# A graph network's dense part: a second-step bias moved from a TensorE product to a POOL tile that VectorE adds

## The chip, the cores and the metric

The kernel runs on one core of a Trainium2 chip. The metric is the device time of one execution in microseconds, as the median of several runs. Beside it stands one profiled execution with its trace, and all durations below come from that.

## The reference

A layer of a graph network on 50000 nodes of 128 features and 12500 edges: a fourth-order Runge-Kutta step between two graph convolutions, then a residual sum and a layer norm.

```
def _gcn_conv(x, W, b, src, dst, dinv):
    h = x @ W
    ... agg = segment_sum(h[src] * norm) + dinv*dinv*h
    return agg + b
x = l2norm(gcn(x, W1, b1))
def f(z):  return gcn(l2norm(gcn(z, Wf1, bf1)), Wf2, bf2) + z
k1 = f(x); k2 = f(x + 0.5*k1); k3 = f(x + 0.5*k2); k4 = f(x + k3)
x = x + (k1 + 2*k2 + 2*k3 + k4)/6
out = layernorm(x_in + gcn(x, W2, b2))
```

Most nodes have no edge. For them each convolution is a plain product with a bias, and they are worked in a dense part. Nodes with edges are worked again in an edge part, which gathers rows.

## The kernel before

After a setup block comes the dense part (lines 384 to 931), then the edge part (from line 948).

The dense part walks over the 50000 rows in 40 iterations (the last overlaps) of 1280 rows: 5 lanes (`LANES`) of two groups (`G`) of 128 rows. Each lane's tile goes through 6 steps (`STEPS`). Step s = 0 multiplies x by W1; s = 1 multiplies x by the product of W1 and Wf1 and gives U1; s = 2, 3, 4 multiply the last normalised direction; s = 5 forms the output row. Weights and data are split in a high and a low half, so that each product is three matmuls (`three_products`, line 126). The bias of a step enters the same PSUM tile `MB[l]` by one more product, a matrix of ones and zeros times a row held in high and low parts (`bias_y` L604, `bias_r` L610, `bias_d` L616, `bias_p` L623), with 512 columns.

The order of work is written out by hand. `ORDER` has 30 slots per iteration, one (step, lane) each; the lanes are shifted by `OFF = (0, 1, 2, 4, 5)` columns of 5 slots, so a lane's next step comes 5 slots on. Each engine runs its own queue over these slots, shifted against the others (`position` in each block):

- TensorE: transposes of the slot ahead (L583 to L593, by the helper's line 133), then the products of this one (L604 to L629).
- ScalarE: the high half `HI` (L653) or `XH` (L651) from the transposed tile `TB`, the sums of squares (L668), their roots (L672), the output rows `Y` (L690).
- VectorE: `hidden` (U1 in L728 for s = 1, U in L734 for s = 2 to 4, R in L741 and L746 for s = 5), then the low half `LO` (L717) or `XL` (L714), then the variance (L780, L785, L788), then `scale`: the clamped root (L756), its reciprocal (L762; `S0[l]`, a column of the tile `xt`, for s = 0, `S[l]` for the others) and for s = 4 the sum WS (L768).
- POOL: `directions` at two slots behind (L830: WO or WE is U times S, for s = 1, 2, 3) and `sums` (L839, L843: WS). A step's W is what TensorE transposes for the lane's next step.

In iterations 1 to 10 POOL has the function `set_rows` besides: at even slots from 2 to 20 a scatter (L863) and a gather (L867) by indirect DMA, and at slot 29 two tensor operations (L875, L877) and two DMAs (L883). In iterations 11 to 20 `get_rows` issues one indirect DMA (L895) at each of those slots. In the others POOL has neither.

For s = 1 the bias product L610 puts `bias_r` (the row `g1_bc`, b1 times Wf1) into PSUM, and L728 forms U1 = MB times S0 plus the row `bf1_bc`. `wait_apart` (line 140) is a wait with an increment of a counter behind it. SP's queue holds the loads and stores of whole tiles.

Of the kernel before, what the change touches and what calls it, by code (L numbers as in the profile page):

```python
# [5 lines left out]
def bass_gnn_rk4_resnorm(  # L6
# [28 lines left out]
    ALU = mybir.AluOpType  # L35
# [3 lines left out]
    P = 128  # L39
# [49 lines left out]
    with ctx:  # L89
# [311 lines left out]
        with ExitStack() as c:  # L401
# [54 lines left out]
            stats_done = lane_sems("stats_done")  # L456
            y_done = lane_sems("y_done")
            w_done = lane_sems("w_done")
            ws_done = lane_sems("ws_done")
            staged = sem("staged", c)  # L460
            scattered = sem("scattered", c)
            slot_x_in = sem("slot_x_in", c)
            slot_scaled = sem("slot_scaled", c)
            slot_out = sem("slot_out", c)
            row_in = sem("row_in", c)
            row_taken = sem("row_taken", c)

            block = c.enter_context(nc.Block())
# [104 lines left out]
            @block.tensor  # L573
            def _(pe):
                def transposes(i, k):
                    if slot(i, k) is None:
                        return
                    s, l, n = slot(i, k)
                    if s == 1:
                        return  # L580
                    if s == 0:
                        pe.wait_ge(x_in[l], count(n, 16, 16))
                        for g in range(G):  # L583
                            mm = transpose(turn(k)[:, g * P:(g + 1) * P], xt[:, l, g, 0:D])
                    else:
                        if s == 5:
                            pe.wait_ge(ws_done[l], count(n, 3, 3))
                        else:
                            pe.wait_ge(w_done[l], count(n, 3, s - 1))
                        of = (WO, WE, WO, WS)[s - 2][l]  # L590
                        for g in range(G):
                            for b in range(KB):
                                mm = transpose(turn(k)[:, (b * G + g) * P:(b * G + g + 1) * P], of[:, g, b * P:(b + 1) * P])  # L593
                    mm.then_inc(transposed[l], 1)

                def products(i, k):
                    if slot(i, k) is None:
                        return
                    s, l, n = slot(i, k)
                    flat = "p g h -> p (g h)"  # L600
                    if s == 0:
                        pe.wait_ge(low[l], count(n, 5, 1))
                        wait(pe, res_done[l], count(n, 2, 0))
                        nc.tensor.matmul(MB[l][:, :], ones_of[0][:, :], bias_y[:, :, :].rearrange(flat), start=True, stop=False)  # L604
                        for g in range(G):
                            mm = three_products(MB[l][:, g * H:(g + 1) * H], lambda b: XH[l][:, g, :], lambda b: XL[l][:, g, :],
                                                w1, 1, False, g == G - 1)
                    elif s == 1:
                        pe.wait_ge(squared[l], count(n, 5, 1))
                        nc.tensor.matmul(MB[l][:, :], ones_of[0][:, :], bias_r[:, :, :].rearrange(flat), start=True, stop=False)  # L610
                        for g in range(G):
                            mm = three_products(MB[l][:, g * H:(g + 1) * H], lambda b: XH[l][:, g, :], lambda b: XL[l][:, g, :],
                                                a1w, 1, False, g == G - 1)
                    elif s < 5:
                        pe.wait_ge(low[l], count(n, 5, s))
                        nc.tensor.matmul(MB[l][:, :], ones_of[s - 2][:, :], bias_d[:, :, :].rearrange(flat), start=s == 2, stop=False,  # L616
                                         skip_group_check=s > 2)
                        for g in range(G):
                            mm = three_products(MB[l][:, g * H:(g + 1) * H], lambda b: HI[l][:, b, g, :],
                                                lambda b: LO[l][:, b, g, :], (nw1, nw2, nw)[s - 2], KB, False, g == G - 1, s > 2)  # L620
                    else:
                        pe.wait_ge(low[l], count(n, 5, 5))
                        nc.tensor.matmul(MB[l][:, :], ones_of[0][:, :], bias_p[:, :, :, :].rearrange("p a g d -> p (a g d)"),  # L623
                                         start=True, stop=False)
                        for g in range(G):
                            three_products(MB[l][:, (G + g) * D:(G + g + 1) * D], lambda b: XH[l][:, g, :],
                                           lambda b: XL[l][:, g, :], gw, 1, False, False)
                        for g in range(G):
                            mm = three_products(MB[l][:, g * D:(g + 1) * D], lambda b: HI[l][:, b, g, :],  # L629
                                                lambda b: LO[l][:, b, g, :], fw, KB, False, g == G - 1)  # L630
                    mm.then_inc(product[l], 1)

                def position(i, k):
                    if isinstance(i, int) and (i, k) == (0, 0):
                        transposes(0, 0)
                    transposes(i, k + 1)
                    products(i, k)

                passes(pe, position)
# [65 lines left out]
            def _(dve):  # L705
# [14 lines left out]
                def hidden(i, k):  # L720
                    if slot(i, k) is None:
                        return
                    s, l, n = slot(i, k)
                    if s == 1:
                        dve.wait_ge(product[l], count(n, 6, 2))
                        dve.wait_ge(s_done[l], count(n, 10, 2))
                        for g in range(G):
                            ins = nc.vector.scalar_tensor_tensor(  # L728
                                out=U1[l][:, g, :], in0=MB[l][:, g * H:(g + 1) * H], scalar=S0[l][:, g:g + 1], in1=bf1_bc[:, :],
                                op0=ALU.mult, op1=ALU.add)  # L730
                        ins.then_inc(u_done[l], 1)
                    elif 2 <= s <= 4:
                        dve.wait_ge(product[l], count(n, 6, s + 1))
                        nc.vector.scalar_tensor_tensor(  # L734
                            out=U[l][:, :, :], in0=U1[l][:, :, :], scalar=(3.0, 7.0, 11.0)[s - 2],
                            in1=MB[l][:, :].rearrange("p (g h) -> p g h", g=G), op0=ALU.mult, op1=ALU.add).then_inc(u_done[l], 1)
                    elif s == 5:
                        dve.wait_ge(product[l], count(n, 6, 6))
                        wait(dve, y_done[l], count(n, 1, 0))
                        for g in range(G):  # L740
                            ins = nc.vector.scalar_tensor_tensor(  # L741
                                out=R[l][:, g, :], in0=MB[l][:, (G + g) * D:(G + g + 1) * D], scalar=S0[l][:, g:g + 1],
                                in1=xt[:, l, g, 0:D], op0=ALU.mult, op1=ALU.add)
                        ins.then_inc(res_done[l], 1)
                        dve.wait_ge(res_done[l], count(n, 2, 1))
                        nc.vector.tensor_tensor(R[l][:, :, :], MB[l][:, 0:G * D].rearrange("p (g d) -> p g d", g=G), R[l][:, :, :],  # L746
                                                ALU.add).then_inc(res_done[l], 1)
# [66 lines left out]
            def _(pool):  # L814
# [18 lines left out]
                def sums(i, k):  # L833
                    if slot(i, k) is None:
                        return
                    s, l, n = slot(i, k)
                    if s == 2:
                        pool.wait_ge(w_done[l], count(n, 3, 2))
                        nc.gpsimd.tensor_tensor(WS[l][:, :, :], WO[l][:, :, :], WE[l][:, :, :], ALU.add).then_inc(ws_done[l], 1)  # L839
                    elif s == 3:  # L840
                        pool.wait_ge(w_done[l], count(n, 3, 3))
                        pool.wait_ge(ws_done[l], count(n, 3, 1))
                        nc.gpsimd.tensor_tensor(WS[l][:, :, :], WS[l][:, :, :], WO[l][:, :, :], ALU.add).then_inc(ws_done[l], 1)  # L843
# [89 lines left out]
        with nc.Block() as block:  # L933

            @block.gpsimd
            def _(pool):
# [2 lines left out]
                             row_taken):  # L939
                    pool.sem_clear(done)  # L940
                for lane in (x_in, t0_out, wo_out, we_out, y_out, transposed, product, high, low, squared,
                             root_done, s_done, u_done, res_done, stats_done, y_done, w_done, ws_done):
                    for done in lane:
                        pool.sem_clear(done)

# [767 lines left out]
```

## Time and profile before

| what | value |
|---|---|
| median of 3 runs | 5423.94 us (5422.45 to 5427.23) |
| profiled execution | 5429.06 us |
| its span, first to last instruction | 5427.2 us |
| TensorE busy | 4295.5 us |
| VectorE busy | 3470.3 us |
| ScalarE busy | 2950.9 us |
| POOL busy | 2904.9 us |
| mean granted clock of TensorE | 0.916 |

The span is the time that the trace covers, and the execution's own time lies 1.9 us above it. Busy time is the sum of an engine's instructions. TensorE's matmuls are pipelined, so their durations overlap. The engines abbreviate as PE (matmuls), PEld (TensorE's weight loads), DVE (VectorE), ACT (ScalarE), POOL and SP.

### The profile page before, as it was taken

The numbers are of one execution on the slowest core, as the hardware profiler recorded it, in microseconds if no ns is written. First come the engines' busy times: TensorE is split into PE (matmuls) and PEld (weight loads), VectorE is DVE, ScalarE is ACT, GpSimd is POOL, SyncE is SP. The second block draws the span as 40 slices with busy tenths as digits, with TensorE's granted clock in tenths as the row PEclk, the third lists the DMA queues.
The fourth block names the chain that finished last, engine by engine and source line by source line (L and its number), as shares of the span: only waits on it lengthen the run. The fifth ranks groups of instructions, "written<-read, shape, count | busy, mean of one in ns | idle before, by whom it ended". The sixth has DMA issues, their size and how long they took to land. (4 is left out here: it accounts for less than half of the span.)

```text
span 5427.2 us, 110597 instructions
## 1 busy us (share of the span) xinstructions
PE 4295.5 (79%) x26759; PEld 3655.8 (67%) x26759; DVE 3470.3 (64%) x10623; ACT 2950.9 (54%) x10502; POOL 2904.9 (54%) x2842
## 2 busy tenths in 40 slices
PE   5888888888888888888884767678887776555876
PEld 4777777777788888888884556547646654554466
DVE  5666766777777777777773656537636544556466
ACT  3555555666666666666662754456666564333633
POOL 2767776555544444444442444356464446555677
PEclk8999999999999999999996976699999888887999
DMA  2444443222222222222233333355565555444633
GB/s 62 123 110 121 122 119 111 105 104 106 105 107 107 108 107 107 109 107 109 107 110 112 70 78 106 108 174 163 148 192 163 156 162 165 140 137 131 189 105 90
DMA packets 555584, 658.48 MB, mean 121 GB/s; under 512 B 66274, under 2 KB 417685, under 8 KB 555348
## 3 DMA queue, kind: packets, MB, share of 16 engines
q1 hardware_dynamic: 494356, 513.16, 27.9%
q0 software_dynamic: 61120, 144.14, 11.6%
q8 instruction: 36, 0.59, 0.0%
q14 instruction: 72, 0.59, 0.0%
HBM read 256.14 MB, written 401.74 MB: 121 GB/s over the span
## 5 line engine op out<-in xcount | busy, mean ns | idle before, releaser
L668 ACT ACTIVATE square<-U 128x256 f32<-128x256 f32 x1600 | 652.8, 410 | 508.8 <-DVE U L734 402.8
L830 POOL TENSOR_TENSOR WO<-U,S 128x512 f32<-128x512 f32 x400 | 415.6, 1042 | 912.1 <-DVE S L762 830.2
L1248 PE MATMUL AB<-CR,M 128*128 128x256 f32 (+1 forms) x2000 | 684.2, 427 | 192.1 <-ACT CR L1345 183.0
L717 DVE TENSOR_TENSOR LO<-TB,HI 128x512 fp32r<-128x512 f32 x800 | 552.2, 690 | 417.6 <-ACT HI L653 411.6
L1243 PE MATMUL AB<-GA,SM 128*128 128x256 f32 (+1 forms) x2000 | 650.5, 412 | 210.4 <-DMA GA<-table_w,src_row 61.2
L653 ACT CAST HI<-TB 128x512 fp32r<-128x512 f32 x800 | 461.6, 577 | 580.9 <-PE TB L133 580.6
L1179 POOL DMA_INDIRECT GA<-table_w,src_row x600 | 590.3, 984 | 316.3 <-issue 190.5
L1523 DVE TENSOR_TENSOR WB<-AB,ZT 128x512 f32<-128x512 f32 (+1 forms) x500 | 318.5, 637 | 622.3 <-ACT CR L1345 618.6
L126 PE MATMUL MB<-nw_hi,LO 128*128 128x256 f32 x2400 | 689.5, 287 | 0.0
L126 PE MATMUL MB<-nw_lo,HI 128*128 128x256 f32 x2400 | 688.6, 287 | 0.0
L126 PE MATMUL MB<-nw_hi,HI 128*128 128x256 f32 x2400 | 687.8, 287 | 0.0
L1248 PEld LDWEIGHTS AB<-CR,M 128*128 128x128 f32 x2000 | 354.3, 212 | 424.1 <-ACT CR L1345 406.2
L1243 PEld LDWEIGHTS AB<-GA,SM 128*128 128x128 f32 x2000 | 388.8, 220 | 300.2 <-issue 172.2
L1345 ACT COPY CR<-AB 1x256 f32<-1x256 f32 (+1 forms) x1000 | 331.8, 332 | 392.0 <-PE AB L1248 391.7
L126 PEld LDWEIGHTS MB<-nw_lo,HI 128*128 128x128 f32 x2400 | 465.8, 194 | 28.9
L734 DVE SCALAR_TENSOR_TENSOR U<-U,MB 128x512 f32<-128x512 f32 x600 | 409.4, 683 | 92.0 <-PE MB L126 86.5
L126 PEld LDWEIGHTS MB<-nw_hi,LO 128*128 128x128 f32 x2400 | 467.6, 195 | 0.0
L126 PEld LDWEIGHTS MB<-nw_hi,HI 128*128 128x128 f32 x2400 | 465.6, 194 | 0.0
L126 PE MATMUL MB<-nw_hi,EL 128*128 128x256 f32 x600 | 234.8, 391 | 265.2 <-DMA RW<-row_dram 248.7
L830 POOL TENSOR_TENSOR WE<-U,S 128x512 f32<-128x512 f32 x200 | 208.6, 1043 | 318.8 <-DVE S L762 317.7
L1185 POOL TENSOR_SCALAR M<-seg_bc 1x256 f32<-1x256 bf16 x200 | 176.8, 884 | 322.3 <-PE AB L1248 320.5
L126 PEld LDWEIGHTS MB<-nw_hi,EL 128*128 128x128 f32 x600 | 132.1, 220 | 298.9 <-issue 177.8
(310 smaller groups left out, 12854.3 us busy)
## 6 DMA issues: line engine op xcount, KB each, us to landing
table_w<-WO SPq DMA_DIRECT2D x400, 256.0 KB, 2.0
table_w<-ZT SPq DMA_DIRECT2D x300, 256.0 KB
B<-table_w SPq DMA_DIRECT2D x300, 256.0 KB, 5.0
table_w<-WE SPq DMA_DIRECT2D x200, 256.0 KB, 2.0
table_ws<-WS SPq DMA_DIRECT2D x200, 256.0 KB, 2.0
table_x<-xt SPq DMA_DIRECT2D x200, 132.0 KB, 1.8
xt<-in_x_dram SPq DMA_DIRECT2D x200, 128.0 KB, 2.3
out_dram<-Y SPq DMA_DIRECT2D x200, 128.0 KB, 1.7
```

Of the source, the lines that this page charges most:

```text
L126: mm = nc.tensor.matmul(out_, part(b), w_[:, b, :] if blocks > 1 else w_[:, :], start=start and m == 0, stop=stop and m == len(terms) - 1, ...
L653: nc.scalar.copy(HI[l][:, :, :, :], turn(k)[:, :].rearrange("p (b g r) -> p b g r", b=KB, g=G)).then_inc(high[l], 1)
L668: sq = nc.scalar.activation(square[l][:, g, :], of, ACT.Square, scale=SHRINK_OF[s], accum_out=norm2[l][:, g:g + 1])
L717: nc.vector.tensor_tensor(LO[l][:, :, :, :], turn(k)[:, :].rearrange("p (b g r) -> p b g r", b=KB, g=G), HI[l][:, :, :, :].bitcast(fp32), ...
L734: nc.vector.scalar_tensor_tensor(out=U[l][:, :, :], in0=U1[l][:, :, :], scalar=(3.0, 7.0, 11.0)[s - 2], in1=MB[l][:, :].rearrange("p (g h) ...
L830: nc.gpsimd.tensor_tensor(to[:, :, :], of[:, :, :], S[l][:, :].unsqueeze(2).to_broadcast([P, G, H]), ALU.mult).then_inc(w_done[l], 1)
L1179: pool.indirect_dma_start(out=GA[r][:, g, 0:width(s)], out_offset=None, in_=table_, in_offset=bass.IndirectOffsetOnAxis(ap=rows_[:, u * G ...
L1185: nc.gpsimd.tensor_scalar(M0[p][0:1, :, :].rearrange("a g p -> a (g p)"), seg_bc[0:1, u * (G * P):(u + 1) * (G * P)], 0.0, None, ALU.is_eq ...
L1243: nc.tensor.matmul(AB[v % 2][:, g, 0:w], SM[v % 2][:, g, :], GA[v][:, g, 0:w], start=True, stop=False)
L1248: nc.tensor.matmul(AB[p][:, g, 0:w], M0[p][:, g, :], CR[1 - g][:, 0:w], start=False, stop=True).then_inc(summed, 1)
L1345: nc.scalar.copy(CR[g][0:1, 0:w], AB[p][0:1, g, 0:w]).then_inc(carried, 1)
L1523: nc.vector.tensor_tensor(WB[r][:, :, 0:w], AB[p][:, :, 0:w], ZT[:, bass.ds(u * G, G), 0:w], ALU.add).then_inc(own_added, 1)
```

## The change

The bias product of s = 1 is gone from TensorE's queue. POOL makes the tile `U[l]` = `g1_bc` times `S0[l]` plus `bf1_bc` by two tensor operations of 128x512 when the lane is at s = 0, under a new counter `g_done`. VectorE's sum for U1 takes this tile as its third operand in place of the row `bf1_bc`, and waits for it. `U[l]` is otherwise written at s = 2 to 4 only. Some counters are opened for the whole kernel and not for the dense part alone.

```
@@ TensorE, products, s == 1
                         pe.wait_ge(squared[l], count(n, 5, 1))
-                        nc.tensor.matmul(MB[l][:, :], ones_of[0][:, :], bias_r[:, :, :].rearrange(flat), start=True, stop=False)
                         for g in range(G):
                             mm = three_products(MB[l][:, g * H:(g + 1) * H], lambda b: XH[l][:, g, :], lambda b: XL[l][:, g, :],
-                                                a1w, 1, False, g == G - 1)
+                                                a1w, 1, True)
@@ VectorE, hidden, s == 1
                         dve.wait_ge(s_done[l], count(n, 10, 2))
+                        dve.sem_inc(waited, 1)
+                        dve.wait_ge(g_done[l], count(n, 2, 2))
                         for g in range(G):
                             ins = nc.vector.scalar_tensor_tensor(
-                                out=U1[l][:, g, :], in0=MB[l][:, g * H:(g + 1) * H], scalar=S0[l][:, g:g + 1], in1=bf1_bc[:, :],
+                                out=U1[l][:, g, :], in0=MB[l][:, g * H:(g + 1) * H], scalar=S0[l][:, g:g + 1], in1=U[l][:, g, :],
                                 op0=ALU.mult, op1=ALU.add)
@@ POOL, sums
-                    if s == 2:
+                    if s == 0:
+                        wait_apart(pool, s_done[l], count(n, 10, 2))
+                        wait_apart(pool, ws_done[l], count(n, 3, 0))
+                        nc.gpsimd.tensor_tensor(U[l][:, :, :], g1_bc[:, :].unsqueeze(1).to_broadcast([P, G, H]),
+                                                S0[l].unsqueeze(2).to_broadcast([P, G, H]), ALU.mult).then_inc(g_done[l], 1)
+                        wait_apart(pool, g_done[l], count(n, 2, 1))
+                        nc.gpsimd.tensor_tensor(U[l][:, :, :], U[l][:, :, :], bf1_bc[:, :].unsqueeze(1).to_broadcast([P, G, H]),
+                                                ALU.add).then_inc(g_done[l], 1)
+                    elif s == 2:
```

## Rows read from the trace of the kernel before

**Rows 1.** The page, busy us and share of the span, by engine.
```profile
PE 4295.5 (79%) x26759; PEld 3655.8 (67%) x26759; DVE 3470.3 (64%) x10623; ACT 2950.9 (54%) x10502; POOL 2904.9 (54%) x2842
```
**Rows 2.** Stretches: limits and length in us, busy us (instructions), granted clock, DMA.
```profile
107.80:887.00 779.20, 647.35 (x4500) 588.46 (x4500) 536.21 (x1602) 424.35 (x1652) 559.47 (x520) 0.93 0.42 118
887.00:1579.60 692.60, 613.10 (x4500) 551.22 (x4501) 499.01 (x1602) 424.79 (x1653) 382.75 (x370) 0.99 0.29 106
1579.60:2722.00 1142.40, 1023.58 (x7650) 927.27 (x7650) 846.94 (x2718) 723.05 (x2804) 479.88 (x425) 1.00 0.29 107
```
**Rows 3.** Groups of instructions from 107.8 to 887: busy, mean ns | idle before.
```profile
L843 POOL TENSOR_TENSOR WS<-WS,WO 128x512 f32<-128x512 f32 x50 | 63.8, 1276 | 4.1
...
L788 DVE TENSOR_SCALAR var<-mv 128x2 f32<-128x2 f32 x50 | 48.1, 962 | 1.7
```
**Rows 4.** The same view of TensorE from 107.8 to 2722.
```profile
L610 PE MATMUL MB<-bias_r,ones_of 128*128 128x512 f32 x185 | 85.4, 462 | 0.0
```
**Rows 5.** TensorE in order of time: start, us, what, idle time before and releaser.
```profile
1925.73 0.48 PE L610 MATMUL MB<-bias_r,ones_of 128*128 128x512 f32 x1
1926.06 0.28 PE L126 MATMUL MB<-a1w_hi,XL 128*128 128x256 f32 x1
...
1927.53 0.66 PE L133 MATMUL TB<-ident,WS 128*128 128x128 f32 x4 [0.59 <-DVE WS L768]
1928.94 0.50 PE L604 MATMUL MB<-bias_y,ones_of 128*128 128x512 f32 x1 [0.76 <-DVE XL L714]
```
**Rows 6.** POOL in order of time, one iteration of the first stretch.
```profile
434.54 1.03 POOL L830 TENSOR_TENSOR WE<-U,S 128x512 f32<-128x512 f32 x1 [4.09 <-DVE S L762]
...
442.92 0.97 POOL L867 DMA_INDIRECT slot_x<-in_x_dram,own_idx  x1 [0.30 <-issue]
444.19 1.00 POOL L863 DMA_INDIRECT node_row<-row_val,at_idx  x1 [0.30 <-issue]
...
453.72 1.05 POOL L830 TENSOR_TENSOR WE<-U,S 128x512 f32<-128x512 f32 x1
...
463.01 1.03 POOL L830 TENSOR_TENSOR WO<-U,S 128x512 f32<-128x512 f32 x1 [0.79 <-issue]
...
470.46 1.06 POOL L830 TENSOR_TENSOR WE<-U,S 128x512 f32<-128x512 f32 x1
...
483.16 1.04 POOL L830 TENSOR_TENSOR WO<-U,S 128x512 f32<-128x512 f32 x1 [6.84 <-DVE S L762]
...
487.85 2.40 POOL L875 TENSOR_TENSOR slot_xs<-slot_x,dinv 128x1320 f32<-128x1320 f32 x1
490.20 2.96 POOL L877 TENSOR_TENSOR slot_xr<-slot_x,b_bc 128x1280 f32<-128x1280 f32 x1
...
499.12 1.03 POOL L830 TENSOR_TENSOR WO<-U,S 128x512 f32<-128x512 f32 x1 [3.13 <-issue]
...
507.25 0.98 POOL L867 DMA_INDIRECT slot_x<-in_x_dram,own_idx  x1 [0.30 <-issue]
```
**Rows 7.** VectorE in order of time, same iteration.
```profile
488.02 0.17 DVE L762 RECIPROCAL xt<-clamped 128x2 f32<-128x2 f32 x1
...
490.69 2.51 DVE L788 TENSOR_SCALAR var<-mv 128x2 f32<-128x2 f32 x1
```
**Rows 8.** POOL and VectorE in order of time, second stretch.
```profile
1118.06 0.96 POOL L895 DMA_INDIRECT row_val<-node_row,at_idx  x1 [0.30 <-issue]
1118.76 0.17 DVE L762 RECIPROCAL xt<-clamped 128x2 f32<-128x2 f32 x1
...
1121.62 1.04 POOL L830 TENSOR_TENSOR WO<-U,S 128x512 f32<-128x512 f32 x1 [2.61 <-DVE S L762]
```
**Rows 9.** POOL and VectorE in order of time, third stretch.
```profile
1936.56 0.25 DVE L785 BATCH_NORM_AGGREGATE mv<-stats 128x2 f32<-128x6 f32 x2 [0.15 <-DVE stats L780]
...
1937.11 0.17 DVE L762 RECIPROCAL xt<-clamped 128x2 f32<-128x2 f32 x1
...
1939.97 1.04 POOL L830 TENSOR_TENSOR WO<-U,S 128x512 f32<-128x512 f32 x1 [5.18 <-DVE S L762]
```

More of the change, by code:

```diff
@@ L458, in bass_gnn_rk4_resnorm @@
             w_done = lane_sems("w_done")
+            g_done = lane_sems("g_done")
             ws_done = lane_sems("ws_done")
             staged = sem("staged", c)
-            scattered = sem("scattered", c)
-            slot_x_in = sem("slot_x_in", c)
+            scattered = sem("scattered")
+            slot_x_in = sem("slot_x_in")
             slot_scaled = sem("slot_scaled", c)
-            slot_out = sem("slot_out", c)
-            row_in = sem("row_in", c)
+            slot_out = sem("slot_out")
+            row_in = sem("row_in")
             row_taken = sem("row_taken", c)
@@ L941, in _ @@
                 for lane in (x_in, t0_out, wo_out, we_out, y_out, transposed, product, high, low, squared,
-                             root_done, s_done, u_done, res_done, stats_done, y_done, w_done, ws_done):
+                             root_done, s_done, u_done, res_done, stats_done, y_done, w_done, g_done, ws_done):
                     for done in lane:
```

## Prediction

> **What bounds the kernel now.** I read the page's busy shares first, then the stretches, then the groups of instructions, then two engines' queues in order of time. The busy shares [rows 1] put TensorE first with 79% and POOL at 54%, but that is a mean over stages with different limits. The change touches only the dense part, so I cut this part by what POOL does besides [rows 2]. One iteration of the dense loop issues 450 matmuls and transposes (5 lanes of 90), so the counts x4500, x4500 and x7650 are 10, 10 and 17 iterations. The first ten (POOL also builds the edge rows) take 77.9 us each with POOL busy for 55.9 us. The next ten (POOL gathers one index column at a time) take 69.3 us with 38.3. The last seventeen (POOL has only its own tensor work) take 67.2 us with 28.2. The lanes do the same arithmetic in all three, so TensorE's rate cannot set the first stretch: what is longer there by 10.7 us per iteration is POOL's queue. The reader is to see that the stretch in which the change adds POOL work to a full POOL is a quarter of the dense part's iterations.
>
> Is TensorE the limit in the other stretches? The bias product has no idle time ahead of it in 185 instances [rows 4], and that alone would look like a saturated engine. In order of time [rows 5] it is otherwise: the products of the second step come early, and behind them TensorE waits 0.59 us for VectorE's WS and then 0.76 us for VectorE's XL. What sets the pace is the ring from product to VectorE to ScalarE to VectorE to POOL to transpose, and the step s = 1 lies in it with time to spare: no wait of any engine ends with it.
>
> **What it removes.** 200 products of 512 columns (5 lanes, 40 iterations). The profile says 462 ns for each, but durations overlap: from start to start the product of rows 5 takes 1926.06 - 1925.73 = 0.33 us, and where the weights were loaded ahead 0.24 us. This is 5 x 0.24 to 0.33 = 1.2 to 1.65 us of TensorE per iteration, 48 to 66 us in all. It stands directly ahead of the waits of rows 5 (1.35 us together, for VectorE), so TensorE comes to the same wait earlier and I cost the gain at nothing. The cover is VectorE's serial work; if it were gone the gain would be those 48 to 66 us. That bound is kept for a rival.
>
> **What it adds on POOL.** Two tensor operations of 128x512 per lane and iteration. The first reads a row broadcast over the groups times a scalar column broadcast along the row; the nearest row is L830 (tensor times S), 1.03 to 1.04 us [rows 6]. The second adds a broadcast row to a full tile; the nearest row is L843, 1276 ns [rows 3]. The broadcast form over groups is also that of slot_xr, 2.96 us for 1280 elements, or 1.18 for 512, so 1.18 to 1.28; I take 1.28 because the plain sum has the same size. The second waits for the first on POOL itself: between WO and WS that wait costs 0.1 us. So a pair is 1.04 + 0.10 + 1.28 = 2.4 us, 12 us per iteration, plus 0.3 us from the moment S0 is written to the start where POOL has nothing to do (estimate: a WO with three such waits in front starts 0.35 to 0.5 us behind its S). Bounds: 2.2 us (1.0 + 1.18) to 2.9 us (both held by 0.3).
>
> **Where POOL's 12 us fall, first stretch.** POOL runs one queue, and the pairs come two slots behind each s = 0 step. I replay one iteration [rows 6, 7].
> Pair 1 comes behind the gather L867 that ends at 443.9; its S0 is written then, so it runs 444.1 to 446.5. The next scatter L863 goes from 444.19 to 446.65, and what follows, to the WE of 453.72, waited for nothing and starts 2.5 us later. Pair 2 comes before the last pair of indirect DMAs of this run: plus 2.3. The WO at 463.01 had waited 0.79 us, so it starts at 467.1, plus 4.0; the WE at 470.46 is plus 3.9. A little behind it POOL becomes idle (6.84 us, ahead of the WO at 483.16) and everyone else's work starts from that WE through the transposes, so all are 3.9 late.
> Pair 3 waits for the S0 of 488.02 to 488.19, now 492.1: it runs 492.4 to 494.9. Behind it in the queue stand slot_xs, slot_xr and their two DMAs, 8.1 us from 487.85 to 496.0 (the WO at 499.12 less its 3.13 us of idle time). They now end at 503.1. That WO loses its spare time: 503.1, plus 4.0.
> Pairs 4 and 5 fall between that WO and the last indirect DMA (ends 508.2), a run of 9.1 us: 503.1 + 9.1 + 4.8 = 517.0. The WE that began the replay at 434.54 comes again at 434.54 + 77.9 = 512.4. The wait ahead of it (4 us) is used up, and it is 4.6 late, with the small gaps 4.8.
> So 4.8 us per iteration of the 12 come through, 48 us in ten. VectorE's L788 comes into it: at 490.69 it took 2.51 us, because slot_xr held it [rows 7]; now slot_xr runs later and L788 meets only the end of pair 3, about 2 us less. But the queue behind pair 3 is POOL's own, so POOL's 503.1 stays and the 2 us are lost again in the wait for WO. Bounds of this term: 2.5 us (only pair 1) to 12 us (no cover).
>
> **Second stretch.** The indirect DMA L895 of 1118.06 stands behind pair 1, whose S0 is written at 1118.93 [rows 8]: pair 1119.3 to 1121.7, DMA to 1122.8, and the WO that started at 1121.62 starts 1.2 us late. Its 2.6 us of idle time hide half the pair. Pair 2 lies in the same kind of run with idle time behind it, and I give it 0.2. The other three meet idle time: 31 of 69.3 us are free on POOL [rows 2]. So 1.4 us per iteration, 14 in ten; 0 to 5 as bounds.
>
> **Third stretch.** S0 is written at 1937.28, the pair ends at 1940.05, and WO stood at 1939.97 behind 5.18 us of idle time [rows 9]: 0.1 us, and 39 of 67.2 us are free on POOL. VectorE's queue gets one more wait and increment ahead of the U1 sum; L785, which has such a pair ahead of it, shows 0.15 us of idle time [rows 9], and I take 0.08 for each of two lanes in five as on the path (0 to 0.75 for five). Together 0.25 us, 4 us in seventeen. Below nothing: 1.4 us gained if TensorE counts. Behind VectorE's wait for the pair stand the next LO and S; the narrowest case is pair 5 against the U1 five slots on, with 0.7 us left in the first stretch.
>
> **Clock.** In the first stretch the granted clock is 0.93, elsewhere in the dense part 0.99 to 1.00 [rows 2], between the levels of 2.4 and 1.2 GHz, and this is the stretch where TensorE waits for POOL. It will wait longer. If the mean fell from 0.93 to 0.90, some 20 us of TensorE's work on the path (estimate, a quarter of the iteration) would take 0.6 us more; I take 0.3 per iteration, 3 in all, and keep 17 for the range.
>
> **Sum.** 48 + 14 + 4 + 3 = 69 us. The profiled execution is 5429.06 us (span 5427.2): 5498. The median of the runs is 5.1 us lower (5423.94), so 5493 is the predicted time.
>
> VectorE against POOL: L788, a sum on 2 elements per row, took 2.51 us and ended with slot_xr, and it averages 962 ns in the first stretch [rows 3, 7]. The Trainium skill, "GPSIMD Engine Reference", Key points, says that POOL shares its SBUF interfaces with VectorE and contends with instructions in a two-port mode or with two SBUF inputs. The row shows the first half; by the rule each L788 that meets one of the new operations would be held up to that operation's end.
>
> **Rivals.**
> A, other side: TensorE's issue time does set the pace in the second and third stretches and half the pairs in the first hide. For it: 60 of 67 us busy [rows 2] and no idle time at L610. Against it: rows 5. 5 x 0.28 = 1.4 us for each of 39 iterations is 55 us, 5369 with nothing lost on POOL. With 48 lost it would be 5417. The point from which it decides is a first-stretch iteration longer by less than 3.9 us (39 x 1.4 / 10 = 5.5, less the 1.6 of the other terms); below it the kernel is faster.
> B: a pair at the head of POOL's queue waits for its S0 and holds the indirect DMAs and the W of other lanes, and the stretch after it does not catch up: 7.5 us in the first, 4 in the second stretch, 115 + 7 = 122, so 5546. For it: S0 arrives just as POOL reaches pair 1. Against: in the replay this wait is 0.2 us for pair 1 and 0.3 for pair 3.
> C: VectorE's L788 is held by one new operation per iteration on the path, 1.28 us in 37 iterations, 47 us on top: 5541. Against it: in program order L788 stands ahead of the S0 that starts a pair, so most pairs begin when it is done.
> D: POOL's idle time swallows the pairs in the first stretch too: 15 us or less, 5424 to 5439. Against it: POOL's run from 434.54 to 463.01 shows one idle piece, the last 0.79 us.
>
> **Chances.** Forecast 0.62 (its own range 5465 to 5525); A 0.12, B 0.09, C 0.06, D 0.11. The range takes in B and C and D: 5430 to 5548, about 0.83. A change of 0.2% (11 us) can be told from none. Faster 0.12 (A), same 0.07 (two thirds of D), slower 0.81.
>
> **What would show it.** Stretches: 82.7, 70.7 and 67.4 us per iteration, POOL busy 12 us more in each (68, 50, 40). WO after the scatter-run four us later against the WE that opens it; slot_xs behind a pair; L788 in the first stretch shorter than 962 ns. TensorE's idle time ahead of L604 grown by what L610 gave. I am wrong if the third stretch is shorter than 66.5 us per iteration (TensorE counted), or the first longer by more than 7 or less than 3.

## The result and the profile after

| | us |
|---|---|
| before, median of 4 runs | 5425.58 (5422.45 to 5433.95) |
| after, median of 4 runs | 5534.92 (5519.21 to 5538.52) |
| ratio | 1.0193, 95% interval 1.0171 to 1.0216 |

The change makes the kernel slower by 109 us, where the prediction had 69. The profiled execution of after has a span of 5535.1 us. The stretches of the dense part, same view and columns as [rows 2], with limits moved to the same iterations:

```profile
110.90:947.20 836.30, 667.61 (x4450) 611.54 (x4450) 558.30 (x1602) 428.65 (x1651) 674.77 (x620) 0.89 0.40 109
947.20:1667.70 720.50, 600.07 (x4450) 538.62 (x4450) 517.55 (x1601) 425.49 (x1651) 501.33 (x471) 1.00 0.28 102
1667.70:2827.00 1159.30, 1023.26 (x7565) 928.98 (x7565) 865.47 (x2720) 722.85 (x2805) 677.19 (x595) 0.98 0.29 106
```

TensorE issues 445 instead of 450 in an iteration. POOL is busy for 67.5, 50.1 and 39.8 us instead of 55.9, 38.3 and 28.2. The iterations take 83.6, 72.05 and 68.2 us, against 77.9, 69.3 and 67.2 before: 5.7, 2.8 and 1.0 us more, which is 57 + 28 + 17 = 102 us in 37 iterations; the part ahead of these stretches gives 3.1 more, and the part behind them 2.9. The first iteration of the second stretch is longer than the others (76.4 us; the other nine take 71.6), as it is before (72.5 and 68.9). VectorE is busy longer too (second stretch 517.6 against 499.0 us), although it has the same instructions. Where, the groups of instructions show. First stretch (columns as in [rows 3]):

```profile
L770 DVE SCALAR_TENSOR_TENSOR WS<-U,S,WS 128x256 f32<-128x256 f32 x100 | 80.5, 845 | 8.7 <-DVE S L764 8.7
L845 POOL TENSOR_TENSOR U<-U,bf_bc 128x512 f32<-128x512 f32 x50 | 64.1, 1281 | 8.9 <-POOL U L842 8.9
L842 POOL TENSOR_TENSOR U<-g_bc,xt 128x512 f32<-128x512 f32 x50 | 52.4, 1049 | 19.6 <-DVE xt L764 18.3 <-issue 0.7
L790 DVE TENSOR_SCALAR var<-mv 128x2 f32<-128x2 f32 x50 | 14.3, 286 | 1.7
```

Second stretch of after, and the same sum in the kernel before:

```profile
L770 DVE SCALAR_TENSOR_TENSOR WS<-U,S,WS 128x256 f32<-128x256 f32 x100 | 55.1, 591 | 8.8 <-DVE S L764 8.8
```

```profile
L768 DVE SCALAR_TENSOR_TENSOR WS<-U,S,WS 128x256 f32<-128x256 f32 x100 | 44.0, 482 | 9.0 <-DVE S L762 9.0
```

The new pair costs what was worked out: 1.05, 0.18 between, 1.28. VectorE's variance instruction (L788 before, L790 now) fell from 962 to 286 ns, as forecast. But the WS sum (L768 before, L770 now), which the prediction didn't touch, rose from 482 to 845 ns in the first and 591 in the second stretch. In order of time in the second stretch, POOL and then VectorE:

```profile
1059.23 0.98 POOL L905 DMA_INDIRECT row_val<-node_row,at_idx  x1
1060.24 1.05 POOL L842 TENSOR_TENSOR U<-g_bc,xt 128x512 f32<-128x512 f32 x1
1061.47 1.29 POOL L845 TENSOR_TENSOR U<-U,bf_bc 128x512 f32<-128x512 f32 x1 [0.18 <-POOL U L842]
1062.90 0.99 POOL L905 DMA_INDIRECT row_val<-node_row,at_idx  x1
...
1061.57 1.86 DVE L770 SCALAR_TENSOR_TENSOR WS<-U,S,WS 128x256 f32<-128x256 f32 x2 [0.16 <-DVE S L764]
1063.36 0.67 DVE L736 SCALAR_TENSOR_TENSOR U<-U,MB 128x512 f32<-128x512 f32 x1
```

Two WS sums take 0.88 us when nothing disturbs them. Here they took 1.86, and they started 0.1 us after POOL's add and ended after it (1062.76). In the kernel before, none of the 370 WS sums of the three stretches starts while a tensor operation runs on POOL, so its trace shows 482 ns everywhere. In the kernel after, 91 of them do. That such a sum, once started, ends only behind POOL's operation is called the hold below.

The first stretch, POOL in order of time; it answers to [rows 6], 111.65 us later at the first row:

```profile
546.19 1.04 POOL L832 TENSOR_TENSOR WE<-U,S 128x512 f32<-128x512 f32 x1 [1.31 <-DVE S L764]
...
555.70 1.04 POOL L842 TENSOR_TENSOR U<-g_bc,xt 128x512 f32<-128x512 f32 x1
556.92 1.29 POOL L845 TENSOR_TENSOR U<-U,bf_bc 128x512 f32<-128x512 f32 x1 [0.18 <-POOL U L842]
558.37 1.01 POOL L873 DMA_INDIRECT node_row<-row_val,at_idx  x1 [0.15 <-issue]
...
567.90 1.06 POOL L832 TENSOR_TENSOR WE<-U,S 128x512 f32<-128x512 f32 x1
...
578.75 1.06 POOL L832 TENSOR_TENSOR WO<-U,S 128x512 f32<-128x512 f32 x1
...
585.99 1.05 POOL L832 TENSOR_TENSOR WE<-U,S 128x512 f32<-128x512 f32 x1
...
597.83 1.04 POOL L832 TENSOR_TENSOR WO<-U,S 128x512 f32<-128x512 f32 x1 [5.99 <-DVE S L764]
...
605.59 2.40 POOL L885 TENSOR_TENSOR slot_xs<-slot_x,dinv 128x1320 f32<-128x1320 f32 x1
607.95 2.93 POOL L887 TENSOR_TENSOR slot_xr<-slot_x,b_bc 128x1280 f32<-128x1280 f32 x1
...
613.71 1.07 POOL L832 TENSOR_TENSOR WO<-U,S 128x512 f32<-128x512 f32 x1
```

Counted from the WE that opens the run, the WE of 453.72 stood at 19.2 and stands at 21.7; the WO of 463.01 at 28.5 and now 32.6 with its wait gone; the WE of 470.46 at 35.9 and now 39.8; the WO of 499.12 at 64.6 and now 67.5, its 3.13 us of idle time gone too. The replay of the prediction gave 21.7, 32.6 and 39.8 for the first three. It put slot_xs at 60.4 and the WO behind it at 68.6; here they start at 59.4 and 67.5. The difference comes from the long wait in the middle: the WO of 483.16 stood at 48.6 and stands at 51.6, so it is 3.0 us later and not 3.9. The WE that opens the run keeps 1.31 us of idle time, where the replay had used it all up. In the ten iterations of this stretch its wait is between 0.01 and 1.31 us, against 4 to 6.5 before.

### The profile page after: what moved, and what is told of

The parts are those of the page before. It is cut to its first block and busy times, and to the rows that moved or that the text cites. A ratio compares the mean times of both kernels' runs of the same rounds, so it can differ in the third digit from the quotient of the medians.

```text
span 5535.1 us, 111437 instructions
## 1 busy us (share of the span) xinstructions
PE 4306.9 (78%) x26559; PEld 3673.3 (66%) x26559; DVE 3534.5 (64%) x10623; ACT 2954.2 (53%) x10502; POOL 3368.4 (61%) x3242
## 5 line engine op out<-in xcount | busy, mean ns | idle before, releaser
L736 DVE SCALAR_TENSOR_TENSOR U<-U,MB 128x512 f32<-128x512 f32 x600 | 409.0, 682 | 67.2 <-PE MB L126 57.9
L133 PE MATMUL TB<-ident,WO 128*128 128x128 f32 x1600 | 270.3, 295 | 119.0 <-POOL WO L832 117.6
```

The lines of the kernel that those rows point to most:

```text
L133: return nc.tensor.transpose(out_, in_, ident[:, :])
L736: nc.vector.scalar_tensor_tensor(out=U[l][:, :, :], in0=U1[l][:, :, :], scalar=(3.0, 7.0, 11.0)[s - 2], in1=MB[l][:, :].rearrange("p (g h) ...
```

## The experiments

All ratios are against the kernel before, run on the same chip. Its own median there was 5411.97 us for the pair alone, the full change again, the full change without the hold, and the full change with the product kept. It was 5420.29 us for the pair without the hold, the product gone, the wait alone and the variance instruction gone, and 5419.63 us for the product doubled and the three kernels with spread rows. Differences in us are between medians.

### POOL's pair alone

```
+            PG = [sb(f"PG{l}", [P, G, H], fp32, c) for l in range(LANES)]
+                    if s == 0:
+                        ... tensor_tensor(PG[l], g1_bc, S0[l], ALU.mult); tensor_tensor(PG[l], PG[l], bf1_bc, ALU.add)
```

> The kernel before with POOL's pair of operations alone: it writes a tile that nobody reads, the bias product stays, and VectorE has no new wait. Theory P (POOL's work costs all: the pair delays what stands behind it in POOL's queue, and VectorE's WS sum is held until POOL's operation ends): 85 to 100% of the 109 us of the full change, 5518 to 5535. The WS sum averages over 0.7 us in the first stretch, 0.48 before. Theory W (the new dependency costs: VectorE's U1 sum waits for the pair, the next LO and S behind it): the pair on a tile of its own costs only what my sum gave, 60 us or less. Theory C (the removed product costs, as TensorE does less and gets a lower clock): third stretch at a granted clock of 1.00 here and 67.4 us per iteration, against 0.98 and 68.2 in the full change.

Measured: 5502.55 us, ratio 1.0159 (1.0142 to 1.0176), 91 us more:

```profile
110.00:939.90 829.90, 662.08 (x4500) 603.57 (x4501) 560.15 (x1601) 427.91 (x1653) 675.40 (x620) 0.91 0.39 110
939.90:1658.90 719.00, 611.85 (x4500) 548.05 (x4500) 514.91 (x1601) 425.68 (x1651) 501.06 (x471) 1.00 0.29 103
1658.90:2808.40 1149.50, 1023.66 (x7650) 927.28 (x7650) 861.57 (x2721) 723.45 (x2807) 677.18 (x595) 1.00 0.29 107
```

These are iterations of 83.0, 71.9 and 67.6 us. The WS sum averages 852 ns in the first stretch. So POOL's work alone, read by nobody, is four fifths of the loss of the full change on this chip (114 us). Theory P had forecast 85 to 100%, and its range of 5518 to 5535 missed. Theory W, with 60 us or less for the pair, falls too. 24 us are left for the rest of the change.

### The pair alone, and the hold taken away

```
-  scalar_tensor_tensor(out=WS[l][:, g, :], in0=U[l][:, g, :], scalar=S[l]..., in1=WS[l][:, g, :], ...)
+  scalar_tensor_tensor(out=WS[l][:, g, :], in0=MB[l][:, g * H:(g + 1) * H], scalar=S[l]..., in1=WS[l][:, g, :], ...)
```

> POOL's pair alone on a tile of its own, and the WS sum takes its first operand from PSUM (what WS adds up is changed), so the hold of VectorE is gone and only POOL's queue is longer. My prediction's sum should then hold: 82.7, 70.7 and 67.3 us per iteration, about 60 to 68 us in all. The theory that the hold is a third of the cost: 20 us or more below the pair alone (90 us). A rival: the clock gives it back, single stretches at half clock and iterations near 72.8 in the second stretch.

Measured: 5488.23 us, ratio 1.0126 (1.0107 to 1.0145), 68 us more. The stretches of this kernel:

```profile
109.10:934.00 824.90, 656.72 (x4500) 603.68 (x4500) 526.70 (x1600) 428.75 (x1652) 673.67 (x619) 0.92 0.38 110
934.00:1642.50 708.50, 607.49 (x4501) 548.07 (x4501) 503.45 (x1601) 426.62 (x1653) 501.91 (x472) 1.00 0.29 104
1642.50:2787.20 1144.70, 1023.54 (x7650) 927.50 (x7650) 856.28 (x2721) 723.26 (x2806) 677.74 (x595) 1.00 0.29 107
```

82.5, 70.85 and 67.3 us per iteration: 46 + 16 + 2 us over the kernel before. The WS sum is at 479 ns in all three. The prediction's sum for POOL's queue was 48 + 14 and 0.1 us per iteration in the third stretch. The difference to the pair alone is the price of the hold: 1.0159 against 1.0126 is 18 us by the ratios, and 23 by the medians. Its largest part is the second stretch with 1.05 us per iteration. In seven of the ten iterations of the first stretch the WE that opens POOL's run now waits for 0.03 us or less, so there the wait is used up as the replay had it.

### The full change, and the hold taken away

The edit to the WS sum is the same, on the changed kernel.

> The full change, but VectorE's WS sum of step 4 takes its first operand from the PSUM tile and not from U, so it has one SBUF tensor and not two (what WS adds up is changed by this). Theory P with the hold: the sum is 0.48 to 0.5 us everywhere and never held; the second stretch loses about 1.0 us per iteration against the full change (71.6 to 70.6), the first 0.5 to 2, the third 0.2 to 0.3: 20 to 35 us less than the full change, 5500 to 5515. If the hold lies off the path: within 5 us of the full change. If the sum is held even so, the hold isn't a matter of the second SBUF operand.

Measured: 5517.77 us, ratio 1.0194 (1.0177 to 1.0211), against 5526.34 for the full change on that chip: 9 us less, not 20 to 35. The sum is at 480 ns everywhere, so the hold is a matter of the second SBUF operand. But the second stretch has hardly a gain, 719.6 against 720.5 us:

```profile
943.40:1663.00 719.60, 613.82 (x4450) 555.74 (x4450) 505.43 (x1601) 425.37 (x1651) 501.38 (x472) 0.96 0.28 102
```

Its iterations alternate between 70.4 and 72.8 us, and the granted clock is 0.96 where it was 1.00. 70.4 is what taking the hold away gives; in every second iteration a piece at half clock gives it back. The expectation missed this. The kernel of the section before, with the bias product in place and without VectorE's new wait, kept a clock of 1.00 there and took 70.3 us in every iteration but the first.

### The full change with the product kept

```
                         pe.wait_ge(squared[l], count(n, 5, 1))
+                        nc.tensor.matmul(MB[l][:, :], ones_of[0][:, :], bias_r..., start=True, stop=False)
```

> The full change with the bias product kept in TensorE's queue besides (the row enters twice). Theory P: TensorE's product is free, so the time is that of the full change within 5 us. Theory C (lower clock from less work): the third stretch is back at 1.00 and 67.8 us per iteration, 5 to 10 us less in all. Rival A of the prediction (TensorE sets the pace): 30 us or more above the full change.

Measured: 5524.24 us, ratio 1.0204 (1.0187 to 1.0221). That is the full change less 2 us, inside the spread of either. The third stretch stays at 0.98 of full clock and 68.2 us, so there the clock loss of the full change does not hang on the product. The first stretch of the profiled execution is another matter:

```profile
111.10:940.50 829.40, 657.62 (x4501) 598.86 (x4501) 561.04 (x1602) 428.07 (x1653) 675.11 (x620) 0.92 0.39 110
```

It takes 829.4 us at a clock of 0.92, where two profiled executions of the full change have 836.3 and 836.2 us at 0.89, and the pair alone 829.9. This is one execution, and the medians do not show these 7 us.

### The full change again

> The full change once more on this chip, to hold the other three against: 1.017 to 1.022 times the kernel before, 83.6, 72.0 and 68.2 us per iteration in the three stretches.

Measured: 5526.34 us, ratio 1.0207 (1.0189 to 1.0224); 83.6, 72.05 and 68.2 us per iteration. It is the measure for the three runs beside it.

### The product gone, nothing in its place

```
-                        nc.tensor.matmul(MB[l][:, :], ones_of[0][:, :], bias_r..., start=True, stop=False)
...
-                                                a1w, 1, False, g == G - 1)
+                                                a1w, 1, True)
```

> The kernel before without the bias product of the second step and without anything in its place (the term g1 is left out). My sum: TensorE's product is ahead of waits for VectorE, so nothing comes of it: 0 within 5 us, 67.2 us per iteration in the third stretch. Rival A: 40 to 66 us faster (65.8 per iteration). If less work on TensorE lowered its clock: granted clock under 1.00 in the third stretch and up to 10 us slower.

Measured: 5437.22 us, ratio 1.0037 (1.0022 to 1.0051): 17 us slower, by leaving out work, where 0 within 5 us was expected. Third stretch:

```profile
1580.60:2741.40 1160.80, 1028.49 (x7565) 934.50 (x7565) 847.78 (x2721) 722.62 (x2808) 479.65 (x425) 0.98 0.29 106
```

Ten of the seventeen iterations still take 67.2 us, not one less. The others take 67.7 or 70.6 to 70.8, and in these the granted clock is at its lower level, 1.2 GHz, for a piece of the iteration. So the forecast of no gain holds in the iterations at full clock, and the mean clock of 0.98 is the loss.

### The product doubled

```
+                        nc.tensor.matmul(MB[l][:, :], ones_of[0][:, :], bias_r..., start=True, stop=True)
                         nc.tensor.matmul(MB[l][:, :], ones_of[0][:, :], bias_r..., start=True, stop=False)
```

> The kernel before with the bias product of the second step issued twice (the second overwrites the first). TensorE has time to spare at this step by my sum: 0 within 5 us, 67.2 us per iteration in the third stretch at a granted clock of 1.00. Rival A: 40 to 66 us slower. If less work there lowers the clock, as the kernel without the product showed, more work may raise it in the first stretch (0.93) and save up to 10 us.

Measured: 5418.98 us, ratio 0.9999 (0.9989 to 1.0009), 67.25 us per iteration of the third stretch:

```profile
1577.60:2720.80 1143.20, 1043.28 (x7736) 943.45 (x7736) 848.87 (x2721) 723.51 (x2807) 480.29 (x425) 1.00 0.29 108
```

TensorE is busy 20 us longer there for 0.8 us of time. Five more of these products per iteration are free, so rival A, TensorE setting the pace, is out from both sides. The gain of up to 10 us by a higher clock in the first stretch, which the expectation allowed, did not show.

### VectorE's extra wait alone

```
                         dve.wait_ge(s_done[l], count(n, 10, 2))
+                        dve.sem_inc(waited, 1)
+                        dve.wait_ge(root_done[l], count(n, 6, 1))
```

> The kernel before with only VectorE's extra increment and a wait on a counter that is long reached, ahead of the U1 sum. If this queue step is the 0.2 us per iteration by which the full change lies above the pair alone in the second and third stretch (71.6 against 71.4, 67.8 against 67.6): 67.4 us per iteration in the third stretch, 5 to 12 us in all. If that difference comes from waiting for the pair itself: 0.

Measured: 5428.84 us, ratio 1.0015 (1.0004 to 1.0026), 8.5 us, and 67.4 us per iteration in the third stretch, 0.2 more. By as much the full change's iterations at full clock lie over those of the pair alone (71.6 against 71.4 us, 67.8 against 67.6). The wait for the pair itself does not show.

### The variance instruction gone

```
-                        nc.vector.tensor_scalar_add(var[l][:, :], mv[l][:, :, 1], EPS_LN).then_inc(stats_done[l], 1)
...
-                        nc.scalar.activation(dev[l][:, :], var[l][:, :], ACT.Sqrt)
+                        nc.scalar.activation(dev[l][:, :], mv[l][:, :, 1], ACT.Sqrt, bias=eps_col[:, 0:1])
```

> The kernel before with VectorE's L788 gone: ScalarE adds the constant as the bias of its square root. L788 took 962 ns in the first stretch and the one held by slot_xr 2.51 us. In the replay of one iteration it stood on the path: 1.5 to 2.5 us per iteration of the first stretch, 0.2 to 0.4 elsewhere: 20 to 35 us faster. If POOL's queue alone sets the first stretch: under 10 us.

Measured: 5372.06 us, ratio 0.9912 (0.9896 to 0.9928), 48 us faster than before, more than expected. The stretches:

```profile
110.00:868.60 758.60, 631.63 (x4501) 576.51 (x4501) 506.08 (x1552) 429.73 (x1653) 559.58 (x520) 0.95 0.42 120
868.60:1555.20 686.60, 607.45 (x4501) 548.50 (x4501) 486.69 (x1551) 429.25 (x1652) 382.97 (x370) 1.00 0.30 107
1555.20:2675.10 1119.90, 1018.03 (x7651) 927.14 (x7651) 825.66 (x2636) 731.19 (x2807) 480.21 (x425) 1.00 0.30 110
```

The gain is 2.1, 0.6 and 1.3 us per iteration. The instruction takes 0.25 us in the third stretch of the kernel before, or 1.25 us for five, and its wait is gone with it. As much comes through, so this VectorE work is on the path there. Whether it counts as time in VectorE's queue or as a step of the chain to ScalarE's square root, the run does not separate. In the first stretch 21 us are gained with POOL's queue as full as before. The theory that this queue alone sets it had under 10, and falls.

### The edge rows spread, and the change on top of it

```
+    SC = CHUNK // 2
+    SS = ET // SC
...
-                with pool.Fori(2, 1 + SWEEP) as i:
+                with pool.Fori(2, 1 + SS) as i:
```

(`set_rows` works on SC = 5 columns per iteration in SS = 20 iterations; the slots of its DMAs lie 5 apart.)

> The kernel before with the edge rows of set_rows built 5 columns per iteration in 20 iterations and not 10 columns in 10, so that POOL's queue is fuller for longer but nowhere as full. Theory that POOL's queue sets the first stretch: twenty iterations of 69 to 71 us in place of ten of 77.9 and ten of 67.2 (the gathers then take iterations 21 to 30), 30 to 55 us faster. If the work as such costs, wherever it stands: no change.

Measured: 5408.64 us, ratio 0.9985 (0.9974 to 0.9995), 8 us faster by the ratio and 11 by the medians, and not 30 to 55. The twenty iterations take 72.1 us each; the first ten:

```profile
109.60:830.90 721.30, 637.16 (x4501) 580.13 (x4501) 519.67 (x1602) 426.90 (x1653) 434.55 (x420) 0.94 0.36 113
```

POOL has 43.5 us of work in each of them, not 55.9, but the granted clock stays at 0.94. A single iteration took from 68.3 to 74.3 us. And the schedule has moved so that the WS sum now meets slot_xs and slot_xr, while the variance instruction is down to under 300 ns:

```profile
L771 DVE SCALAR_TENSOR_TENSOR WS<-U,S,WS 128x256 f32<-128x256 f32 x100 | 59.5, 636 | 8.8 <-DVE S L765 8.5
```

So this kernel has the hold of the WS sum without the change of this case, 636 in place of 482 ns. How much of the missing gain is the hold and how much the clock, no run tells.

> The full change on the kernel with spread rows. The pair's price should follow how full POOL's queue is: 2 to 3.5 us in each of twenty iterations, 2.8 in ten, 1.0 in eight, so 75 to 105 us above the spread kernel; if POOL's idle time now takes the pairs, 50 or less.

Measured: 5508.11 us, ratio 1.0164 (1.0150 to 1.0179), 99 us above the spread kernel, inside the range of 75 to 105. The price is 3.1 us in each of twenty iterations (75.2 against 72.1), where it was 5.7 in each of ten: POOL's queue is less full, but there are twice as many such iterations, and the total is nearly the same.

> The spread rows and no L788 on VectorE, without the change of this case: if the two gains are independent, 48 us (L788) and 30 to 55 (spread) add up, 5325 to 5345; if both are the same wait, held by slot_xr, 5350 to 5370.

Measured: 5358.13 us, ratio 0.9889 (0.9874 to 0.9903), the fastest of all and 61 us under the kernel before; it lacks the change of this case. It lies in the range given for one and the same wait (5350 to 5370), but that range had counted on 30 to 55 us from the spread. With the gains as measured, 48 and 8 to 11, the two add up within the intervals.

## Why the prediction was right and where it was not

The direction, the place and the mechanism of the main term held. The size did not: the forecast was 5493 us with a range of its own of 5465 to 5525, and 5534.92 lies above it. The wide range, 5430 to 5548, holds it because it left room for rivals B and C. Step by step:

- **The product's gain is nothing.** Right as a gain: doubling it costs 0.0%, and without it no iteration is shorter than 67.2 us. Below nothing the step missed: leaving the product out alone cost 17 us, through the clock. The prediction looked for a clock loss in the first stretch only. TensorE's idle time ahead of the product with `bias_y` grew as forecast in kind, from 31.3 to 40.6 us in the third stretch, but this is 0.55 us per iteration and not the 1.2 to 1.65 of the removed products.
- **The pair, 2.4 us.** 1.05 + 0.18 + 1.28 = 2.51 us; the gap between the two was taken as 0.10.
- **First stretch, 4.8 us per iteration.** POOL's queue alone cost 4.6 in the kernel with the hold taken away, and the full change 5.7. That the stretch is longer than the others by POOL's queue alone, as the prediction opens, is too strong: without the variance instruction it was 2.1 us per iteration shorter, 0.7 more than the third stretch gained.
- **Second stretch, 1.4 us.** The queue alone cost 1.6, the full change 2.8. This is the term most out of proportion: VectorE's hold is 1.05 us of it, and the wait 0.2.
- **Third stretch, 0.25 us.** The queue alone cost 0.1, with the hold 0.4, with the wait 0.6, and the full change 1.0; the last 0.4 are a piece at half clock in most iterations.
- **L788 shorter in the first stretch.** Right in kind: 286 ns in place of 962 is 3.4 us less per iteration, where the replay had about 2.
- **Clock, first stretch.** Forecast to fall from 0.93 to 0.90; it was 0.92 with the queue alone, 0.91 with the hold and 0.89 with the full change. No run gives its price there by itself.
- **Rival A.** Out: the product doubled costs nothing, and the first stretch grew by 5.7 us, not by less than 3.9.
- **Rival B.** POOL does wait for S0 at the head of a pair (19.6 us ahead of L842 in ten iterations of the first stretch). But the queue alone cost 4.6 and 1.6 us per iteration in the first two stretches, as the replay had it, and not 7.5 and 4.
- **Rival C.** Its mechanism came true on another instruction. It priced VectorE held by POOL at L788, which [rows 7] shows held. What was held is the WS sum, which reads both U and WS from SBUF: 845 ns, against 479 with one operand in PSUM. Of the 40 us by which the forecast was short, the hold is 18 to 23. The Trainium skill, "GPSIMD Engine Reference", Key points, says that POOL contends with VectorE instructions in a two-port mode or with two SBUF inputs. The prediction used the first half alone. The traces agree with both: L788 at 962 ns in [rows 3] for the one, the WS sum for the other.
- **Rival D.** Out: the pairs cost 4.6 us per iteration of the first stretch, 46 us and not 15 or less.
- **The sum.** 68 us measured for the pair in POOL's queue with no hold, where the terms for it (48, 14, 2 for the third stretch) and the 3 for the clock make 67. Then 18 to 23 for the hold, which the sum had not, and 8.5 for VectorE's wait, of which it had 3. That leaves 10 to 20 of the 109 to 114 us. In the third stretch the clock holds 7 of these, with the product kept as without it. In the first stretch another 7 go with the product, by the one profiled execution that has it back. By the medians the missing product's share cannot be told: alone it costs 17 us, but putting it back into the full change gives 2, inside the spread. That is open, and so is what makes the clock fall.

## What to carry to other kernels

Before moving work to an engine that is idle on average, list which instructions of its neighbour overlap with its new work in time, not only what stands behind it in its queue: here a held VectorE sum was about a fifth of the loss, and the trace of before could not show it at that sum, as nothing had overlapped. Test whether an engine sets the pace by doubling the suspected instruction: it costs one line, and it answers what 90% busy does not. And an instruction that is "only 0.25 us" on the engine that carries the serial path can be worth more than a 512-column product on the engine that is busiest: here 48 us against nothing.

## What the runs showed of the hardware

- VectorE's scalar_tensor_tensor with two SBUF tensors of 128x256, started while POOL's tensor operation ran, ended 0.28 to 0.36 us after POOL's operation did (0.28 in the median of 91 cases): up to 1.8 us in place of 0.48. With its first operand in PSUM it took 0.48 us throughout. Beside an indirect DMA's issue on POOL it took 0.48 us too (20 cases in the kernel before).
- Taking five products (1.2 to 1.65 us, the prediction's estimate) out of an iteration of 67.2 us lowered the mean granted clock from 1.00 to 0.98, and single iterations rose to 70.8 us. Taking the hold away from VectorE in the full change (second stretch) did the same, 1.00 to 0.96; with the pair alone and the product in place it did not, 1.00 and 1.00. In these kernels less work or less waiting could end in more time.
- Filling POOL's queue more evenly (43.5 in place of 55.9 us of work in an iteration) left the granted clock at 0.94 and gave 8 to 11 us.
